# Attention in units of two sequences, with fp32 TensorE work gathered once per unit

## The edit

A unit is two sequences; a pair has four units. The scores of a unit fill one bank (512 columns), and each softmax step is one instruction on 512 columns in place of two on 256. TensorE's order in a pair is four stretches, each with its fp32r products first and its fp32 work (transpositions, value products, mixing) at the end. No hardware loop is used; the orders of all engines are rewritten to match, the last pair has no special order, its low parts of x1 are made on GpSimd as for other pairs, and ScalarE makes the key blocks from SBUF and no longer from PSUM. The core of the diff:

```diff
-        att = sb("att", [P, 4, HKV, S])
+        att = sb("att", [P, 2, 2 * HKV, S])
...
-            def shift(i, s):
-                pool.wait_ge(sm["maxed"], 8 * i + s + 1)
-                m = rowmax[:, s % 2, :].unsqueeze(2).broadcast_to([P, HKV, S])
-                nc.gpsimd.tensor_tensor(att[:, s % 4], att[:, s % 4], m, ALU.subtract).then_inc(sm["shifted"], 1)
+            def shift(k, u):
+                pool.wait_ge(sm["maxed"], unit(k, u) + 1)
+                m = rowmax[:, u % 2, :].unsqueeze(2).broadcast_to([P, 2 * HKV, S])
+                nc.gpsimd.tensor_tensor(att[:, u % 2], att[:, u % 2], m, ALU.subtract).then_inc(sm["shifted"], 1)
...
+                if pair(n):
+                    shift(n, 0)
+                    if n > 0:
+                        rope_sum(n, 1)
...
+            def scores(k, u):
...
+                for b in range(2):
+                    at = 2 * (u % 2) + b
+                    keys = slice(S * at, S * at + S)
+                    last = split_product(b_s[:, HKV * S * b:HKV * S * b + HKV * S],
...
+                last.then_inc(sm["scored"], 1)
...
+            def body(k):
+                n, p = k + 1, k - 1
+                scores(k, 1)
+                project_q(n, 0, 0)
+                project_q(n, 0, 1)
+                add_experts(k - 2, 1)
+                project_kv(n, 0)
+                values(p, 3)
+                probs_T(k, 0)
+                mix(n, 1)
+
+                scores(k, 2)
+                output_projection(p, 0..3)
+                transpose_qk(n, 0)
+                probs_T(k, 1)
+                values(k, 0)
+
+                scores(k, 3)
+                project_q(n, 1, 0)
+                output_layers(p, 0, 0)
+                project_q(n, 1, 1)
+                output_layers(p, 0, 1)
+                probs_T(k, 2)
+                values(k, 1)
+                transpose_gated(p, 0)
+
+                scores(n, 0)
+                add_experts(p, 0)
+                project_kv(n, 1)
+                output_layers(p, 1, 0)
+                output_layers(p, 1, 1)
+                transpose_qk(n, 1)
+                mix(n + 1, 0)
+                probs_T(k, 3)
+                values(k, 2)
+                transpose_gated(p, 1)
```

More of the change, by code:

```diff
@@ L194, in program, with unit @@
         stored = [sem(f"stored{t}") for t in range(2)]
[L196 to L203, removed]
         def pair(k):
             return 0 <= k < PAIRS
+        def unit(k, u):
+            return UNITS * k + u
+        ROUNDS = range(-2, PAIRS + 1)
         block = ctx.enter_context(nc.Block())
@@ L254, in v_to_dram, with store @@
                              vst[:, t, :]).then_inc(v_scr[t], 16)
[L256 to L268, removed]
+            def store(p, t):
+                sp.wait_ge(sm["y_sb"], 2 * (2 * p + t) + 2)
+                sp.dma_start(out_t[2 * p + t], y[:, t, :]).then_inc(stored[t], 16)
@@ new lines, in body @@
+            def body(k):
+                n, p = k + 1, k - 1
+                if pair(p):
+                    if p > 0:
+                        sp.wait_ge(sm["gated"], 2 * p)
+                    sp.dma_start(ids[:, :], lang[p]).then_inc(sm["ids_in"], 16)
+                    if p > 0:
+                        sp.wait_ge(sm["x1_sum"], 2 * p)
+                    else:
+                        sp.wait_ge(sm["wfull_l"], C)
+                    sp.dma_start(xres[:, :, :], xT_p[:, :, 2 * P * p:2 * P * p + 2 * P]).then_inc(sm["xres_in"], 16)
+                if pair(n + 1):
+                    load_tokens(n + 1, 0)
+                if pair(k - 2):
+                    store(k - 2, 1)
+                if pair(n):
+                    v_to_dram(n, 0)
@@ L281, in body @@
[L281 to L303, removed]
+                if pair(n + 1):
+                    load_tokens(n + 1, 1)
@@ L305, in _ @@
+                if pair(n):
+                    spread_v(n, 0)
+                if pair(p):
+                    store(p, 0)
+                if pair(n):
+                    v_to_dram(n, 1)
+            for k in ROUNDS:
+                body(k)
+            store(PAIRS - 1, 1)
             for t in range(2):
[L306 to L309, removed]
+                sp.wait_ge(stored[t], 16 * PAIRS)
@@ L333, in rope_sum, with k_blocks_low @@
                                         ALU.add).then_inc(sm["roped"], 1)
[L335 to L343, removed]
+            def k_blocks_low(n, t):
+                pool.wait_ge(sm["kT_l"], 2 * n + t + 1)
+                for h in range(2):
+                    heads = slice(h * HKV // 2, (h + 1) * HKV // 2)
+                    shape = [P, HKV // 2, P]
+                    nc.gpsimd.tensor_tensor(Kbd_lo[:, t, heads, :], kT_lo[:, t, :].unsqueeze(1).broadcast_to(shape),
+                                            group[:, heads].unsqueeze(2).broadcast_to(shape),
+                                            ALU.mult).then_inc(sm["kbd_l"], 1)
             def x1_low(p, h):
@@ L355, in fused_low @@
                     subtract(bc_lo[:, :], fused[:, m % 2, :], bc_hi[:, :], sm["fused_l"])
[L357 to L374, removed]
-                        for c in range(C // 2, C):
-                            pool.wait_ge(sm["w2b2_h"], c + 1)
-                            subtract(w2b2_lo[:, c, :], w2b2_raw[:, c, :], w2b2_hi[:, c, :], sm["w2b2_l"])
-                        for c in range(C):
-                            pool.wait_ge(sm["wo_h"], c + 1)
-                            subtract(wo_lo[:, c, :], wo_raw[:, c, :], wo_hi[:, c, :], sm["wo_l"])
-                    if s == 2 and k >= 0 and pair(k + 1):
-                        rope_sum(i + 1, 0)
-                    if s == 3 and pair(k - 1) and k < PAIRS - 1:
-                        x1_low(i - 1, 0)
-                        x1_low(i - 1, 1)
-                    if k == 0 and s == A2R_SLOT:
-                        pool.wait_ge(sm["a2r_h"], 1)
-                        subtract(fw_lo[:, :, 0:ROUT], a2r_sb[:, :, :], fw_hi[:, :, 0:ROUT], sm["a2r_l"])
-                    if (k, s) in FUSED_SPLITS:
-                        fused_low(FUSED_SPLITS.index((k, s)))
@@ L392, in _, with body @@
-            steps(pool, body)
-            normalise(PAIRS - 1, SLOTS - 1)
+            def body(k):
+                n, p = k + 1, k - 1
+                if pair(k):
+                    normalise(k, 0)
+                    shift(k, 1)
+                    k_blocks_low(k, 1)
+                    normalise(k, 1)
+                if k == 1:
+                    fused_low(C)
+                if pair(n) and n > 0:
+                    rope_sum(n, 0)
+                if pair(k):
+                    shift(k, 2)
+                if pair(p):
+                    x1_low(p, 0)
+                if k == 0:
+                    pool.wait_ge(sm["a2r_h"], 1)
+                    subtract(fw_lo[:, :, 0:ROUT], a2r_sb[:, :, :], fw_hi[:, :, 0:ROUT], sm["a2r_l"])
+                    fused_low(0)
+                if pair(k):
+                    normalise(k, 2)
+                if pair(p):
+                    x1_low(p, 1)
+                if pair(k):
+                    shift(k, 3)
+                if k == 0:
+                    fused_low(1)
+                if pair(n):
+                    k_blocks_low(n, 0)
+                if pair(k):
+                    normalise(k, 3)
+                if k == 0:
+                    fused_low(2)
+                if k == -1:
+                    for c in range(C // 2, C):
+                        pool.wait_ge(sm["w2b2_h"], c + 1)
+                        subtract(w2b2_lo[:, c, :], w2b2_raw[:, c, :], w2b2_hi[:, c, :], sm["w2b2_l"])
+                if pair(n):
+                    shift(n, 0)
+                    if n > 0:
+                        rope_sum(n, 1)
+                if k == -1:
+                    for c in range(C):
+                        pool.wait_ge(sm["wo_h"], c + 1)
+                        subtract(wo_lo[:, c, :], wo_raw[:, c, :], wo_hi[:, c, :], sm["wo_l"])
+                if k == 0:
+                    fused_low(3)
@@ L442, in exps, with probs_T_copy @@
-            def exps(i, s):
-                act.wait_ge(sm["shifted"], 8 * i + s + 1)
-                nc.scalar.activation(att[:, s % 4], att[:, s % 4], ACT.Exp,
+                    last = nc.scalar.activation(Kbd_hi[:, t, g, :], kT_hi[:, t, :].bitcast(F32), ACT.Identity,
+                                                scale=group[:, g:g + 1])
+                last.then_inc(sm["kbd_h"], 1)
+            def probs_T_copy(k, u):
+                if (k, u) == (0, 0):
+                    act.wait_ge(sm["w2b2_l"], C)
+                act.wait_ge(sm["pT"], unit(k, u) + 1)
+                if unit(k, u) >= 2:
+                    act.wait_ge(sm["pv"], unit(k, u) - 1)
+                nc.scalar.copy(PTs[:, u % 2].rearrange("p b h n -> p (b h n)"), b_pt[:, :]).then_inc(sm["pT_sb"], 1)
@@ L546, in _, with body @@
-            steps(act, body)
-            p, q = PAIRS - 2, PAIRS - 1
-            probs_T_copy(q, q, 6)
```

(351 more changed lines are left out.)

533 lines of the change are left out of this document (107 added, 426 removed).

## The computation

```python
h   = einsum('bct,bcd->bdt', x, weights[condition])        # mixing of the 32 tokens of a sequence
q, k, v = h @ Wq.T, h @ Wk.T, h @ Wv.T                     # 32 query heads, 8 key heads, 16 wide
qr, kr  = rope(q), rope(k)
att = softmax(qr @ kr.T / sqrt(16) + causal_mask) @ v      # the top-k keeps all 32 keys
x   = x + att @ Wo.T
z   = x @ W.T + 2 * sum_e gate_e(x) * (x @ A_e.T) @ B_e.T  # top-2 gates of 8 experts
out = x + z @ Wf.T + bias + sum_e c_e * (z @ Af_e.T) @ Bf_e
```

## Where the time went without the edit

| | before |
|---|---|
| time, median of 3 runs | 341.84 us (340.93 to 342.81) |
| span of the profiled execution | 339.6 us |
| TensorE busy | 311.4 us (92%), 2124 instructions |
| VectorE busy | 236.6 us (70%), 688 instructions |
| ScalarE busy | 143.5 us (42%), 407 instructions |
| GpSimd busy | 164.6 us (48%), 204 instructions |
| chain that ended last | TensorE 80%, VectorE 7%, ScalarE 4%, GpSimd 4% |

### Profiler output for the unedited kernel

One profiled execution on the slowest core, in us unless ns is written; L12 is line 12 of the kernel. 1 busy time (PEld: TensorE's weight loads), 2 busy tenths in 40 slices (PEclk: granted clock), 3 DMA queues, 4 the chain that ended last, 5 costly groups with the idle time before them and its releaser, 6 DMA issues.

```text
span 339.6 us, 6989 instructions
## 1 busy us (share of the span) xinstructions
PE 311.4 (92%) x2124; PEld 268.6 (79%) x2124; DVE 236.6 (70%) x688; ACT 143.5 (42%) x407; POOL 164.6 (48%) x204
## 2 busy tenths in 40 slices
PE   0698599999999999999999999999999998788994
PEld 0566587878898898989888989888988887676894
DVE  2458868676578776877687857875787668667554
ACT  3228423555353534363536263535444352633210
POOL 1007766667734565545643754466536735643000
PEclk9999799999999999999999999999999999999998
DMA  7892011021202121302120311132011101101001
GB/s 261 288 377 49 9 40 64 4 47 25 88 4 77 11 75 62 78 5 75 62 65 14 78 63 25 54 76 65 6 43 44 62 5 46 41 1 65 31 33 62
DMA packets 34712, 21.91 MB, mean 65 GB/s; under 512 B 22658, under 2 KB 28930, under 8 KB 34306
## 3 DMA queue, kind: packets, MB, share of 16 engines
q1 hardware_dynamic: 32722, 15.07, 16.2%
q10 hardware_dynamic: 1968, 6.57, 5.2%
HBM read 16.39 MB, written 5.24 MB: 64 GB/s over the span
## 4 chain that ended last, share of the span: by engine, by line
PE 80%; DVE 7%; ACT 4%; POOL 4%; issue 2%; SPq 1%; DMA 1%; DVEq 0%; ACTq 0%
PE b_out L836 30%; PE b_qkv L836 21%; PE b_s L836 7%; PE b_o L904 6%; PE b_mix L844 4%; PE b_pt L892 4%; PE b_qkv L869 2%; PE b_out L955 2%; ACT Kbd_hi L433 2%; PE b_out L953 2%; PE b_out L966 2%; DVE w2b_lo L565 1%; POOL att L323 1%; DMA wbd<-wcond_dram 1%; ACT wqkv_raw L440 1%
## 5 line engine op out<-in xcount | busy, mean ns | idle before, releaser
L323 POOL TENSOR_TENSOR att<-att,rowmax 128x256 f32<-128x256 f32 x64 | 39.5, 617 | 48.8 <-DVE rowmax L611 48.6
L328 POOL TENSOR_TENSOR att<-att,rowinv 128x256 f32<-128x256 f32 x64 | 39.5, 617 | 38.5 <-DVE rowinv L617 38.4
L444 ACT ACTIVATE att<-att 128x256 f32<-128x256 f32 x64 | 27.0, 422 | 71.2 <-POOL att L323 71.2
L836 PE MATMUL b_out<-fw_hi,wfull_hi 128*128 128x324 f32 x224 | 55.5, 320 | 0.0
L608 DVE TENSOR_TENSOR att<-b_s,const 128x256 f32<-128x256 f32 x64 | 26.8, 418 | 33.2 <-PE b_s L836 33.1
L836 PE MATMUL b_qkv<-wqkv_hi,hT_hi 128*128 128x512 f32 (+1 forms) x128 | 46.1, 360 | 1.6 <-DVE hT_lo L565 1.4
L341 POOL TENSOR_TENSOR Kbd_lo<-kT_lo,const 128x512 fp32r<-128x512 f32 x32 | 33.7, 1055 | 26.2 <-DVE kT_lo L565 26.2
L836 PE MATMUL b_qkv<-wqkv_hi,hT_lo 128*128 128x512 f32 (+1 forms) x128 | 43.9, 343 | 0.0
L836 PE MATMUL b_qkv<-wqkv_lo,hT_hi 128*128 128x512 f32 (+1 forms) x128 | 43.8, 342 | 0.0
L836 PEld LDWEIGHTS b_out<-fw_hi,wfull_hi 128*128 128x128 f32 x224 | 38.5, 188 | 2.4 <-issue 1.2
L440 ACT COPY wqkv_raw<-b_pt 128x256 f32<-128x256 f32 x64 | 24.4, 381 | 35.5 <-PE b_pt L892 35.4
(11 more groups left out here) (144 smaller groups left out, 754.1 us busy)
## 6 DMA issues: line engine op xcount, KB each, us to landing
xt<-x_dram SPq DMA_DIRECT2D x16, 256.0 KB, 2.7
wfull<-xT_dram SPq DMA_DIRECT2D x8, 512.0 KB, 3.4
out_dram<-afbf_sb SPq DMA_DIRECT2D x16, 256.0 KB, 2.1
wqkv_raw<-wqkv_dram ACTq DMA_DIRECT2D x4, 384.0 KB, 5.5
wqkv_raw<-w2b_dram ACTq DMA_DIRECT2D x1, 1280.0 KB, 9.2
wbd<-wcond_dram SPq DMA_DIRECT2D x64, 4.0 KB, 1.6
afbf_sb<-afbf_dram ACTq DMA_DIRECT2D x1, 1024.0 KB, 4.7
wfull<-wf_dram ACTq DMA_DIRECT2D x1, 1024.0 KB, 5.6
```

The source lines that it names most:

```text
L323: nc.gpsimd.tensor_tensor(att[:, s % 4], att[:, s % 4], m, ALU.subtract).then_inc(sm["shifted"], 1)
L328: nc.gpsimd.tensor_tensor(att[:, s % 4], att[:, s % 4], r, ALU.mult).then_inc(sm["normed"], 1)
L444: nc.scalar.activation(att[:, s % 4], att[:, s % 4], ACT.Exp, scale=float(HD) ** -0.5).then_inc(sm["expd"], 1)
L836: last = nc.tensor.matmul(dst, a, b, start=(first and c == 0 and n == 0), stop=(final and c == len(chunks) - 1 and n == 2))
```

## Forecast, written ahead of the run

TensorE was taken to set the pace, so only a shorter TensorE stream could gain: 341.8 - 10 (fewer returns) + 2 (rope sum) + 2 (tail) = 336 us, with a range of 327 to 347 us.

## On the chip

New time over old: 1.055, so slower.

The kernel became slower: 361.44 us (359.0 to 362.25, 4 runs) against 341.71 us (340.93 to 342.81, 4 runs), a ratio of 1.055 with a 95% interval of 1.052 to 1.059.

A forecast was written before the change was run, and what follows sets the result against it.

The forecast's parts named there:

- Each return from fp32 to fp32r costs 0.10 us: TensorE's order: about 16 returns per pair become 4, saving 12 x 0.10 = 1.2 us per pair, near 10 us in all.
- A chain of six steps in a unit: Softmax on GpSimd and VectorE: six 512-column steps last some 6 us, mostly fitting a unit of about 8 us.
- only the second rope sum waits: End of the rope chain: the sum stands behind a GpSimd shift, costing 0.3 us per pair, 2 us in all.
- Giving up the special tail: Last pair: losing its own banks and VectorE splits adds 2 us.
- Writing the loop out: Looped pairs: no gain seen, since the looped stretch shows no idle time.
- The strongest way to a slower kernel: All 32 units: in-order queues and coarser steps make TensorE wait about 0.5 us each, 16 us; about 348 us, slower chance 0.24.
- the gathering: TensorE's fp32 work grouped once per unit, so fewer returns to fp32r: near 10 us saved over eight pairs.

## Afterwards

### Why the prediction was wrong

The main cause of the slowdown is the new order of the closing rounds: TensorE has no held-back work there while it waits for chains on other engines. With the old closing order put back, together with the last pair's own banks and VectorE's low parts of its x1, and all else of the change kept, the kernel took 345.3 us where it took 361.4 us. The stretch from the last pair's second q and k transposition to the end is 54.1 us before, 65.9 us after and 48.9 us with that order put back.

- *Each return from fp32 to fp32r costs 0.10 us, and 12 fewer per pair save 1.2 us, near 10 us in all.* Right as a mechanism, and a little high in size. The traces show the 16 returns before and the 4 after. With the new wait taken off TensorE in five middle rounds, which brings one return back, the period of a pair was 34.51 us against 35.82 us in the old kernel, 1.31 us less; 0.28 us of that comes from writing the loop out, which leaves 1.03 us for the new order, close to the 1.1 us of 11 returns. But the saving was counted as if nothing else would end later: with the change as it stands the period is 35.97 us.
- *A chain of six steps in a unit lasts some 6 us of the unit's 8 and mostly fits; only the second rope sum waits, 0.3 us per pair.* This step failed in the steady rounds. A unit lasts 9 us (a quarter of the period), and the rope sum cost 0.16 us. What ended last was the weighing of the experts on VectorE at the end of the pair: TensorE waited 1.04 us for its products and 0.30 us for those of the first tile. Some of the 1.04 us is the sum of the gates, which took 0.82 us beside a GpSimd step where it took 0.15 us before. With that tile's transposition moved behind the next half projection, and VectorE's low parts of q and of the mixed tokens ahead of the weighing, in five rounds, the kernel took 355.9 us, 5.6 us less.
- *Giving up the special tail adds 2 us.* This is the step that failed most. It cost 11.8 us by the traces, and 16.2 us came back when the closing order was restored. The term was priced for the lost banks and VectorE steps alone, and the waits that end on these two are 1.3 us of the new tail. What the old tail did besides was hold output layers of the pair before back and set them between the steps of the last pair's chains. Without them TensorE idles 18.2 us in the last 65.9 us, and its mean granted clock there is 0.88 of 2.4 GHz against 0.98 before: it stood at 1.2 GHz right behind a wait of 2.44 us and again behind waits of 1.00 and 0.68 us, so the work behind these waits ran slower too.
- *The head was not priced.* The diff also moved pair 1's first mixing behind pair 0's last transpositions, for which TensorE waits 4.75 us. That mixing was one of the few things that could have filled the wait, and its result then came 1.7 us late. By pair 1's second transposition the new kernel is 6.0 us behind, of which up to 1.7 us can be scatter between traces; with the opening put back it took 355.1 us, 6.4 us less.
- *Writing the loop out brings nothing.* Right for the whole time: the old kernel with its loop written out took 341.2 us against 341.3 us. Its looped pairs did become 0.28 us shorter each, some 1.1 us in all, within the scatter of the runs.
- *The strongest way to a slower kernel: TensorE waits 0.5 us in each of 32 units, for 348 us.* The waits of the steady rounds are near that, but they only eat the gain (+1.9 us over six rounds). The 17.8 us beyond it lie at the two ends, which the sum took for nearly unchanged.

With the ends and the middle put right together, the kernel took 331.3 us, 0.966 of the old one (0.963 to 0.970). In the traces about half of that gain lies in the six middle pairs, where the gathering was measured; the other half lies in the closing stretch, and there no run shows how much of it comes from fewer returns. The rewritten orders of the opening, the middle and the end together cost 30.1 us (361.4 against 331.3 us), about three times what the gathering was priced at.

### What to carry to other kernels

Where the order of a pipeline is rewritten, price the first and the last round by themselves: list each chain that leaves the busiest engine and what stands in that engine's queue to fill it, since work held back from the round before is worth as much as the chain is long. A saving on the busiest engine counts only after asking which chain ends next at the place where it arrives earlier. A stretch of idle time costs more than itself where the granted clock falls behind it.

### What the runs showed of the hardware

VectorE's shortest steps grew long beside GpSimd. The sum of the two gates (8 columns, both inputs in SBUF) took 148 ns on average before and 694 ns after; one of them runs from 223.88 to 224.70 us and ends with a GpSimd step that runs from 223.63 to 224.68 us. Of the 16 such sums in a run, 13 took 0.82 us in the kernel after, each ending with a GpSimd step; in the kernel before no GpSimd step ran beside any of them, and they took 145 to 149 ns. In the same way the step that makes the language bias took 1.16 us and ended with the rope sum at 221.4 us. The Trainium skill, page "SBUF — State Buffer", section "SBUF: two separate sides", says that VectorE and GpSimd share one pair of SBUF ports as an exclusive lock, held for a whole instruction, and that a VectorE operation with two SBUF inputs needs it against a GpSimd step that reads SBUF. By that rule a step behind a GpSimd step waits for its end whatever its own size, and the trace agrees for the gates: 0.82 us for a step that took 0.15 us alone. The sum of the gates lies in the chain ahead of TensorE's transposition. It now falls together with a GpSimd step, and that step lasts 1.05 us where one on 256 columns took 0.62 us.

A return to fp32r after fp32 work costs 0.10 us behind four value products in the kernel before (0.22 against 0.12 us to the next start) and 0.09 us behind a block of twenty fp32 products in the kernel after (0.20 against 0.11 us). So the length of the block made no difference here; the number of returns did.
